# Stacked keys and doubled queries in the third network's attention, and norms moved inside the projections before them

### What is the reference?

```python
h = jnp.maximum(_layernorm(x, axis=-1), 0.0)
x = x + _L2_gnn_ref(h, edge_index, edge_attr_8, ...)   # third network
h = jnp.maximum(_layernorm(x, axis=-1), 0.0)
x = x + _L3_gnn_ref(h, edge_index, ...)                # fourth network
return x

# third network, on its input x (here h)
z = _layernorm(x, ln_att_g, ln_att_b)
q = (z @ Wq.T + bq).reshape(n, H, D)      # k and v alike
s = jnp.einsum('ehd,ehd->eh', q[src], k[dst]) / np.sqrt(D) + att_bias
alpha = segment_softmax(s, src)           # written out in the reference
agg = jax.ops.segment_sum(alpha[:, :, None] * v[dst], src, num_segments=n)
x = x + agg.reshape(n, C) @ Wo.T + bo
z = _layernorm(x, ln_ff_g, ln_ff_b)
return x + jax.nn.silu(z @ W1.T + b1) @ W2.T + b2

# fourth network
h = jax.nn.relu(x @ W1 + b1) @ W2 + b2
return h + jax.ops.segment_sum(h[col], row, num_segments=h.shape[0])
```

### What was edited?

Third network's attention: the high part of a head's 64 key rows and their low part are stacked into 128 rows (a DMA of GpSimd's moves the low part over to the other half of the partitions), the queries are doubled over both halves by DMA, tile by tile, and split into a high and a low part by ScalarE and VectorE. A score then is two F32R matmuls over 128 rows in place of one float32 matmul over 64. The odd heads' stack lies where x was, so x is saved to DRAM and loaded back at the end of the attention. The heads run in the order 1, 3, 5, 7, 0, 2, 4, 6.

The norms pre2 and z1 run in batches of 4, 4 and 2 tiles inside conv2, and their transposes stand between conv2's matmuls and the groups of qkv2. The norm pre3 and the projection r3 run in the same way inside down2, in banks 6 and 7. In conv3 the term of the bias is added to x before the last products. Weight buffers of the fourth network move to other places of the arena (not shown).

```diff
+HEAD_ORDER = [1, 3, 5, 7, 0, 2, 4, 6]
+STACK_ORDER = [(1, 0), (1, 1), (0, 0), (1, 2), (0, 1), (0, 2)]
...
+        STACKED = [QUERIES[0], [part(f"odd_{c}", aX + c * N, N) for c in range(KC)]]
...
-            t = at("conv2")
-            for i in range(NT):
-                wait(sp, S["x_upd"], t("x_upd"), i + 1)
-                load(xs_rows[i], X[:, i, :], "x_saved")
-            load(WV.raw, A["w2"][2], "w2_in")
...
+            for a, b in BATCHES:
+                t = at("conv2")
+                for i in range(a, b):
+                    wait(sp, S["x_upd"], t("x_upd"), i + 1)
+                    load(xs_rows[i], X[:, i, :], "x_saved")
+                t = at("pre2")
+                for i in range(a, b):
+                    wait(sp, S["pre_rows"], t("pre_rows"), i + 1)
+                    load(x2_rows[i], X[:, i, :], "x2_saved")
+            load(WV.raw, A["w2"][2], "w2_in")
...
+            wait(sp, S["s_done"], t("s_done"), BH * (NT - 1) + BH // 2)
+            load_tile(sp, X, x2_dram[:, :].rearrange("(t p) d -> p t d", p=P), "x_back")
...
+            def move_keys(k):
+                odd, j = STACK_ORDER[k]
+                a, n = CHUNKS[j]
+                to = 64 - 64 * odd
+                for c in range(KC):
+                    wait(gp, S["k_parts"], at("qkv2")("k_parts"), KC * k + c + 1)
+                    gp.dma_start(STACKED[odd][c][to:to + 64, a:a + n].bitcast(F32),
+                                 KEYS[1][c][64 * odd:64 * odd + 64, a:a + n].bitcast(F32)).then_inc(S[f"k_moved{odd}"], 16)
+            def double_queries(i):
+                if i >= 2:
+                    wait(gp, S["s_done"], at("att2")("s_done"), BH * (i - 1))
+                for half in range(2):
+                    for odd in range(2):
+                        gp.dma_start(T3[64 * half:64 * half + 64, :, 500 * (i % 2) + P * odd:500 * (i % 2) + P * odd + P],
+                                     T2[64 * odd:64 * odd + 64, :, i * P:(i + 1) * P]).then_inc(S[f"q_in{i % 2}"], 16)
+            for k in range(3):
+                move_keys(k)
+            gp.wait_ge(S["k_moved1"], 16 * KC * 2)
+            gp.wait_ge(S["k_moved0"], 16 * KC)
+            double_queries(0)
+            move_keys(3)
+            move_keys(4)
+            gp.wait_ge(S["k_moved1"], 16 * KC * 3)
+            gp.wait_ge(S["k_moved0"], 16 * KC * 2)
+            double_queries(1)
+            move_keys(5)
+            for i in range(2, NT):
+                double_queries(i)
...
+            def stacked_parts(t, k):
+                odd, j = STACK_ORDER[k]
+                a, n = CHUNKS[j]
+                rows = slice(64 * odd, 64 * odd + 64)
+                for c in range(KC):
+                    wait(v, S["k_hi"], t("k_hi"), KC * k + c + 1)
+                    v.tensor_tensor(KEYS[1][c][rows, a:a + n], T3[rows, c, a:a + n], STACKED[odd][c][rows, a:a + n].bitcast(F32), ALU.subtract).then_inc(S["k_parts"], 1)
+            def double_parts(t, i):
+                a = 500 * (i % 2)
+                for c in range(KC):
+                    wait(v, S["q_hi"], t("q_hi"), KC * i + c + 1)
+                    v.tensor_tensor(KEYS[1][c][:, a:a + 250], T3[:, c, a:a + 250], KEYS[1][c][:, a + 250:a + 500].bitcast(F32), ALU.subtract).then_inc(S["q_parts"], 1)
...
+            def second_conv(t, t_pre, t_norm, turn):
+                def again(k):
+                    a, b = BATCHES[k]
+                    for i in range(a, b):
+                        wait(v, S["pre_rows"], t_pre("pre_rows"), i + 1)
+                        o = v.bn_stats(BN[:, i, :], X[:, i, :])
+                    step(o)
+                    statistics(t_norm, k, a, b)
                 for i in range(NT):
+                    wait(v, S["upd_done"], t("upd_done"), i + 1)
+                    v.tensor_tensor(X[:, i, :], X[:, i, :], bank(i % 4), ALU.add).then_inc(S["x_upd"], 1)
+                    wait(v, S["x_upd"], t("x_upd"), i + 1)
+                    o = v.bn_stats(BN[:, i, :], X[:, i, :])
+                    if i == 2:
+                        low_part(WK, t, 0)
+                    if i in (3, 7):
+                        step(o)
+                        statistics(t_pre, i // 4, *BATCHES[i // 4], done="pre_stats")
+                        scales(t_pre, i // 4, *BATCHES[i // 4], root="pre_std", done="pre_rstd")
+                        again(i // 4)
+                    if i in (4, 8):
+                        scales(t_norm, i // 4 - 1, *BATCHES[i // 4 - 1])
+                    for d in {4: [0, 1], 5: [2], 6: [3], 8: [4]}.get(i, []):
+                        turn(d)
+                    if i == 5:
+                        low_part(WQ, t, 1)
+                step(o)
+                statistics(t_pre, 2, *BATCHES[2], done="pre_stats")
+                turn(LEAD)
+                scales(t_pre, 2, *BATCHES[2], root="pre_std", done="pre_rstd")
+                again(2)
...
+                    if stack_keys is not None:
+                        for k in {1: [0], 3: [1], 5: [2, 3], 7: [4]}.get(i, []):
+                            stacked_parts(t, k)
...
+                if stack_keys is not None:
+                    stacked_parts(t, 5)
+                    double_parts(stack_keys, 0)
...
+            def third_rows(t, t_norm, t_rows):
+                def hidden(c):
+                    wait(v, S["grp_done"], t_rows("grp_done"), c + 1)
+                    v.tensor_scalar(V[:, c, 0:256], bank(6 + c % 2, P, 256), 0.0, None, ALU.max).then_inc(S["out_d"], 1)
+                for i in range(NT):
+                    wait(v, S["res_in0"], t("res_in0"), 32)
+                    step(v.tensor_tensor(X[:, i, :], X[:, i, :], V[:, i, :], ALU.add))
+                    wait(v, S["upd_done"], t("upd_done"), i + 1)
+                    v.tensor_tensor(X[:, i, :], X[:, i, :], bank(i % 4), ALU.add).then_inc(S["x_upd"], 1)
+                    wait(v, S["x_upd"], t("x_upd"), i + 1)
+                    o = v.bn_stats(BN[:, i, :], X[:, i, :])
+                    if i in (3, 7, 9):
+                        step(o)
+                        statistics(t_norm, i // 4, *BATCHES[i // 4])
+                        scales(t_norm, i // 4, *BATCHES[i // 4])
+                    for c in {6: [0, 1], 7: [2], 8: [3]}.get(i, []):
+                        hidden(c)
+                for c in range(4, NT):
+                    hidden(c)
...
+                    if third and n % heads == 3 and n < steps - heads:
+                        double_parts(t, n // heads + 1)
...
-            update(at("conv2"), X, split_after={2: WK, 4: WQ})
+            turn = norm_turns(at("z1"), "affine")
             for k in range(2):
                 v.wait_ge(S[f"ct_saved{k}"], 32 * NT // 2)
-            norm(at("pre2"), X, "relu")
-            t = at("z1")
-            for i in range(NT):
-                wait(v, S["xn_ready"], t("xn_ready"), i + 1 - NT)
-                o = v.bn_stats(BN[:, i, :], X[:, i, :])
-            step(o)
-            turn = norm(t, X, "affine", in_parts=True)
-            qkv(at("qkv2"), 0.125, turn, cwr("z1"), True)
+            second_conv(at("conv2"), at("pre2"), at("z1"), turn)
+            qkv(at("qkv2"), 0.125, lambda d: turn(d) if d > LEAD else None, cwr("z1"), True, stack_keys=at("att2"))
             attention(at("att2"), BH, True)
             t = at("z2")
             turn = norm_turns(t, "affine")
-            update(at("wo2"), X, split_after={5: WU2[0], 7: WU2[1]}, norm_at=t, turn=turn)
+            update(at("wo2"), X, split_after={5: WU2[0], 7: WU2[1]}, norm_at=t, turn=turn, back=True)
             for d in range(LEAD, NT + 2):
                 turn(d)
             split(CWS[1], cwr("z2"))
-            update(at("down2"), X, residual=True)
+            third_rows(at("down2"), at("pre3"), at("r3"))
             v.wait_ge(S["ctd_in"], 32 * NT)
             for i in range(NT):
                 v.tensor_tensor(CTD[i][:, i * P:(i + 1) * P], CTD[i][:, i * P:(i + 1) * P], IDENT[0:P, 0:P], ALU.add).then_inc(S["dense_ready"], 1)
-            norm(at("pre3"), X, "relu")
-            t = at("r3")
-            for g in range(NT):
-                wait(v, S["grp_done"], t("grp_done"), g + 1)
-                v.tensor_scalar(V[:, g, 0:256], bank(g % 4, P, 256), 0.0, None, ALU.max).then_inc(S["out_d"], 1)
-            take_groups(at("prop3"), T2, 2)
             t = at("conv3")
             wait(v, S["gb_in"], t("gb_in"), 16)
+            wait(v, S["xn_ready"], t("xn_ready"))
+            for i in range(NT):
+                o = v.scalar_tensor_tensor(X[:, i, :], GB[:, 0, :], DEG1[:, i:i + 1], X[:, i, :], ALU.mult, ALU.add)
+            step(o)
+            take_groups(at("prop3"), T2, 2)
             for i in range(NT):
                 wait(v, S["upd_done"], t("upd_done"), i + 1)
-                step(v.tensor_tensor(X[:, i, :], X[:, i, :], bank(i % 4), ALU.add))
-                v.sem_inc(S["x_upd"], 1)
```

(147 more changed lines are left out.)

42 lines of the change are left out of this document (23 added, 19 removed).

### What did one profiled run look like?

One profiled execution on the slowest core, in us unless ns is written; L12 is line 12 of the kernel. 1 busy time (PEld: TensorE's weight loads), 2 busy tenths in 40 slices (PEclk: granted clock), 3 DMA queues, 4 the chain that ended last, 5 costly groups with the idle time before them and its releaser, 6 DMA issues.

```text
span 3284.7 us, 41413 instructions
## 1 busy us (share of the span) xinstructions
PE 2936.6 (89%) x16876; PEld 2335.3 (71%) x16876; DVE 1682.8 (51%) x3224; ACT 1098.8 (33%) x1576; POOL 781.6 (24%) x532
## 2 busy tenths in 40 slices
PE   2887539999999999999999999999968999999998
PEld 2786428977799777998788987554556777776744
DVE  7895226657455574555745547231242555555322
ACT  0013126643355442553425544111031333333310
POOL 4888840012234320244202441100000000000000
PEclk9999869999999999999999999999988999999999
DMA  7432269671011110111101124300123435522130
GB/s 225 76 59 33 20 118 326 217 223 48 20 33 34 41 48 15 36 34 30 54 7 43 34 55 112 91 16 13 54 65 86 107 77 123 123 68 76 34 90 31
DMA packets 127241, 245.83 MB, mean 75 GB/s; under 512 B 81750, under 2 KB 83975, under 8 KB 121325
## 3 DMA queue, kind: packets, MB, share of 16 engines
q1 hardware_dynamic: 29326, 152.37, 16.9%
q0 software_dynamic: 91648, 64.84, 10.2%
q10 hardware_dynamic: 6078, 25.97, 2.2%
HBM read 160.83 MB, written 87.59 MB: 76 GB/s over the span
## 4 chain that ended last, share of the span: by engine, by line
PE 68%; DVE 9%; POOL 9%; issue 6%; DMA 5%; ACT 3%; ACTq 0%; POOLq 0%; SPq 0%; DVEq 0%
PE banks L1672 11%; PE banks L1579 8%; PE banks L1662 6%; PE banks L1655 6%; PE banks L1748 5%; POOL cnt_odd L535 4%; PE banks L1588 4%; PE banks L1589 3%; PE banks L1590 3%; PE banks L1598 3%; PE banks L1599 3%; PE banks L1600 3%; POOL cnt_tab L535 3%; DVE arena L929 3%; DMA lc_tab<-arena 3%
## 5 line engine op out<-in xcount | busy, mean ns | idle before, releaser
L1672 PE MATMUL banks<-arena 125*125 125x128 f32 (+1 forms) x4800 | 561.4, 273 | 0.0
L1672 PEld LDWEIGHTS banks<-arena 125*125 125x125 f32 x4800 | 545.6, 189 | 0.0
L929 DVE CUSTOM_DVE_ANT_0 arena<-banks,arena 125x1250 f32<-125x1250 f32 x240 | 427.5, 1781 | 4.8 <-issue 4.7
L1662 PE MATMUL banks<-arena 125*125 125x125 f32 x2400 | 316.5, 280 | 110.5 <-ACT arena L1441 110.2
L560 POOL DMA_INDIRECT bia_tab<-arena x160 | 198.8, 1243 | 828.6 <-DVE arena L905 785.9
L1437 ACT ACTIVATE arena<-banks 125x750 f32<-125x750 f32 x240 | 190.9, 795 | 609.5 <-PE banks L1662 594.9
L1662 PEld LDWEIGHTS banks<-arena 125*125 125x125 f32 x2400 | 288.3, 192 | 136.0 <-ACT arena L1441 113.0
L1441 ACT ACTIVATE arena<-arena 125x1250 f32<-125x1250 f32 x240 | 320.8, 1337 | 78.4 <-DVE arena L932 77.9
L1579 PE MATMUL banks<-arena 128*125 128x512 f32 (+1 forms) x640 | 269.7, 572 | 2.6 <-DVE arena L745 1.0
L928 DVE MEMSET arena<- 125x1 f32 x240 | 14.2, 59 | 491.9 <-PE banks L1648 233.2
L555 POOL DMA_INDIRECT arena<-bia_tab,arena x160 | 201.2, 1258 | 144.3 <-DMA bia_tab<-arena 101.6
(11 more groups left out here) (254 smaller groups left out, 5112.1 us busy)
## 6 DMA issues: line engine op xcount, KB each, us to landing
bia_tab<-arena POOLq DMA_DIRECT2D x9, 5000.0 KB, 69.0
arena<-bia_tab SPq DMA_DIRECT2D x9, 4375.0 KB
arena<-in_w SPq DMA_DIRECT2D x32, 1024.0 KB, 5.1
arena<-lc_tab SPq DMA_DIRECT2D x30, 546.9 KB
arena<-key_dram SPq DMA_DIRECT2D x19, 500.0 KB, 4.1
cnt_tab<-arena ACTq DMA_DIRECT2D x1, 6187.5 KB, 29.4
cnt_odd<-arena ACTq DMA_DIRECT2D x1, 6187.5 KB, 44.8
cnt_tab<-cnt_odd POOLq DMA_DIRECT2D x10, 610.4 KB, 8.9
```

The lines of the kernel that those rows point to most:

```text
L929: v.tensor_tensor_reduce(out=pairs(PR[:, n % 2, :]), in0=halves(n % 2), in1=add, scale=1.0, scalar=-3.0e38, op0=ALU.add, op1=ALU.max, accu ...
L1662: o = pe.transpose(hv[:, j // 2, (j % 2) * P:(j % 2 + 1) * P], PR[:, n % 2, j * P:(j + 1) * P], IDENT[0:P, 0:P])
L1672: o = pe.matmul(bank(6 + i % 2)[:, h * dh:(h + 1) * dh], PT[:, n % 2, j * P:(j + 1) * P], V[:, j, h * dh:(h + 1) * dh], start=(j == 0), st ...
```

### What were the times without the change?

| what | value |
|---|---|
| median of 3 executions | 3276.26 us (3274.33 to 3290.82) |
| profiled execution: time, span | 3286.42 us, 3284.7 us |
| PE busy, share of the span | 2936.6 us, 89% |
| DVE, ACT, POOL busy | 51%, 33%, 24% |
| mean granted clock of TensorE | 0.968 |
| PE busy from 2600 to 2900 us, inside att2 | 97.6 to 98.0 of each 100 us |
| bias tables in the same stretch (2600 to 2700 us) | two transfers of 4375 KB each start and end within some 20 us |

### What happened to the run time?

The kernel now needs 2.9% less time.

The changed kernel takes 3189.07 us in the median of four executions (3180.84 to 3190.96), against 3279.95 us for the kernel before. The ratio is 0.9714, with a 95% interval of 0.9682 to 0.9746, so it is faster by 2.9%. The forecast was 3238 us.

The account below looks back on a forecast made before the run. TensorE was taken to bound the touched stages, save for gaps where it waits for a norm. Terms: 27 + 7 + 1 + 11 - 8 = 38 us off 3276, so 3238 us, with a range of 3212 to 3272 us.

Parts of the forecast that it names:

- The scores: Third network's attention: six F32R matmuls make 2.23 us a step against 2.37 us in float32, 11 us less in all.
- The norms inside conv2: Behind conv2, TensorE's idle time and low clock while pre2 and z1 run alone nearly all go: 27 us less.
- The norm and projection inside down2: Behind down2, 5.7 us of idle time and a clock of 0.56 go, less a short tail: 7 us less.
- Conv3's shorter steps: In conv3, shorter VectorE steps give 1 us.
- Against it: Third network's attention: query pieces held up between bias table packets, and a slower start behind the last key moves: 8 us lost.
- the prediction's strongest case for a slower kernel: Eight query transfers each land 8 to 10 us late, behind the bias load, x late too: 80 us more, 3310 us.

### Why the prediction had the right direction and the wrong size

The forecast was 3238 us with a range of 3212 to 3272 us; the kernel took 3189.07 us. The gain was 91 us by the medians and 38 were forecast. One term of the sum was mis-sized, and it is the main cause of the outcome.

**The scores (forecast: 11 us less, and 8 us lost for what goes with them; measured: 52 us less in all).** The prediction said that TensorE is full in the third network's attention, so its own work counts; this held. With float32 scores put back and the norms left where the change put them, the kernel took 3241.51 us, 52 us more. In the traces the steps themselves are worth 68 us: from the fourth group of transposes to the last product of that attention it is 453.6 us with float32 scores and 385.5 us with the stack. The wrong step was the price of an F32R product. The prediction multiplied the mean durations of the page, 385 and 359 ns, by six and had 2.23 us a step, against 2.37 us of busy time for float32. But the records of matmuls overlap, and the page of the profile says that their ends are modelled. A step of the first network's attention, in the trace of the kernel before, had shown it (start, length):

```profile
1402.02 0.40 PE L1648 MATMUL banks<-K_high,T_high 128*125 128x500 f32 x1
1402.25 0.39 PE L1646 MATMUL banks<-K_high,Q_high 128*125 128x500 f32 x1
1402.48 0.39 PE L1647 MATMUL banks<-T_low,Q_high 128*125 128x500 f32 x1
1402.71 0.40 PE L1648 MATMUL banks<-K_high,T_high 128*125 128x500 f32 x1
1402.94 0.28 PE L1646 MATMUL banks<-K_high,Q_high 128*125 128x250 f32 x1
1403.06 0.28 PE L1647 MATMUL banks<-T_low,Q_high 128*125 128x250 f32 x1
```

A product over 500 columns holds TensorE for 0.23 us and one over 250 columns for 0.12 us; the rest of each record lies over the next one. Four and two of them are 1.16 us, and 1.22 us were measured from the first product of a group to what follows it. The busy time per line did not help: the three lines of a score take turns, and each line's time overlaps the next line's. The float32 products are all of one line, so their busy time counts overlaps once, and its 2.37 us a step was near the 2.26 us that a group took. So the two sides were read in different measures. The loads of weights of the float32 scores give their distances in the kernel before:

```profile
2604.12 0.18 PEld L1655 LDWEIGHTS banks<-arena 64*125 64x125 f32 x1 [0.23 <-issue]
2604.54 0.18 PEld L1655 LDWEIGHTS banks<-arena 64*125 64x125 f32 x1 [0.24 <-issue]
2604.96 0.18 PEld L1655 LDWEIGHTS banks<-arena 64*125 64x125 f32 x1 [0.24 <-issue]
```

In float32 a product is two instructions (480 records for the 240 products of the attention), 0.42 us apart, so 500 columns cost 0.84 us, against 0.46 us for two F32R products that carry high and low parts. The Trainium skill ("Perfetto Trace Analysis", "Engine Utilization") gives TensorE's full rate as 307.2 G elements a second and half of it for FP32_LOW_HIGH. As estimates from that page, counting 128 elements to a column, 500 columns take 0.21 us at the full rate and 0.42 us at half of it. The trace agrees if F32R runs at the full rate and each float32 instruction at half, with 0.23 and 0.42 us, and it shows that a float32 product takes two such instructions.

Two runs show that this is the cause and not something that came with it. With a third F32R product in each score, the mean step grew by 0.569 us, from 4.928 to 5.497 us, which is close to the sum of the distances (0.58 us) and about half of the durations' sum (1.08 us). With one float32 product over the 128 stacked rows, the kernel took 3259.85 us (one execution), the group of scores 2.34 us and the step 5.89 us, where they are 2.33 and 5.88 us with 64 rows. So the filled rows alone save nothing; the type of the operands does, and the stack puts the key's two parts into one pass.

In a single step, of a saving of 1.04 us in the scores, 0.94 us reached the step: the rest of the step grew from 3.62 to 3.72 us, with a new wait of some 0.33 us for VectorE's eviction in front of the scores. As a mean of 71 steps, 1.00 us was saved.

**The norms inside conv2 (forecast: 27 us; measured: 24 us).** The idle time and the low clock were read from the right stretches. With the norms put back behind conv2 the kernel took 3212.89 us, 24 us more. In the traces 26.0 us are saved up to the first values, and 2.7 us are given back before the first scores, where the last splits of keys and queries stand. With the norms put back, 22.4 of the 26.0 us come back; the cause of the rest is not shown.

**The norm and projection inside down2 (forecast: 7 us; seen: 4.0 us in the traces of before and after).** In the trace after, TensorE still idles 1.6 and 2.6 us in the last two stretches of 10 us, from 3100 to 3120 us, at a clock of 1.00 where it had been 0.56. This part was not run by itself, so its share is read from the traces only. Conv3's shorter steps were put at 1 us, and 0.8 us is seen.

**Against it (forecast: 8 us lost; seen: 11.4 us at the start of the attention).** The prediction said that the short pieces of the queries would be held up between those of the bias tables, for a few us, spread over the tiles, and that the start of the attention would be slower. Only the start suffers. There the key moves and the second tile's queries are asked for while two bias tables load, and the queries land 14.7 to 26.0 us after they were issued. The start, up to the fourth group of transposes, takes 47.7 us; it takes 36.3 us with float32 scores, without any moves. The 41.8 us of the kernel before are a poorer measure, as its clock was at 0.50 for 30.7 us there and for 20.5 us in the kernel with float32 scores. With the second bias table held back until the moves are done, the start is 32.3 us, and the kernel took 3167.13 us. So what the moves cost at the start was mostly the second table's load beside them.

In the later tiles the queries are held up too, but it costs nothing. The four transfers of a tile are issued about 0.6 us apart, and the bias table 0.5 us behind the last of them. The first three land in 2.4 to 3.0 us, and the last one, which ScalarE needs as well, 8.7 to 10.2 us after its issue. From issue to landing, the first three and the last of one tile:

```profile
arena<-arena POOLq DMA_DIRECT2D x3, 125.0 KB, 2.8
...
arena<-arena POOLq DMA_DIRECT2D x1, 125.0 KB, 8.7
```

So the delay of 8 to 10 us that the prediction's strongest case for a slower kernel put on each of eight tiles was there. What it had wrong was the wait: ScalarE comes to these queries 4.7 to 6.2 us after they have landed. (Its sum does not come out either: 3238 and 80 us are 3318 us, not 3310.) The Trainium skill ("DMA: Bandwidth & Descriptors", "Queues, rings and completion order") says that each DMA engine takes turns between queues packet by packet and drains a whole packet before it switches. The traces agree in kind, with 2.4 us for queries that go ahead of a bias table and up to 26.0 us for those among its packets; they do not show the turns themselves. They count the 1,024 pieces of a tile's queries as 128 packets of 3,500 or 4,500 bytes.

x came back in time: from the last product of the attention to the end of down2's first tile, 113.9 us after and 114.1 us before, and 112.4 us in the kernel with float32 scores, which does not load x back.

The parts seen, 52, 24, 4 and 1 us, make 81 of the 91 us. The other 10 us are not settled. Some 5 us of them may be the clock at the start of the attention, which came back later in the trace of the kernel before; the rest is about what medians of the unchanged kernel differed by (3275.49, 3278.67 and 3279.95 us in three sets of executions).

### What carries over to other kernels?

Price a matmul by the distance between two starts in the order of time, in a stretch where TensorE waits for nothing; its mean duration holds time that lies over the next product as well, and busy times of lines that take turns overlap. A float32 product costs 0.84 us where an F32R one costs 0.23 us over 500 columns, so two F32R products over stacked high and low parts can win where the inner dimension fills only half of the rows and TensorE bounds the stage. The stack is not the whole of it: with a third F32R product in each score the step was 5.50 us, still below the 5.89 us of float32, so by these prices a plain split into three products would gain as well, some 0.4 us a step as an estimate from these two steps, without key moves or doubled queries; that kernel was not run. When small transfers feed the next stage, issue all of them well ahead of the large one, or hold the large one back for them: a lead of 0.5 us did not save the last of four. Judge them by the last one to land, not by their median.

### What did the runs show of the hardware?

In float32 the number of rows has no price: a group of scores over 128 rows took 2.34 us and one over 64 rows 2.33 us. A transfer of 125 KB between partitions landed in 2.4 us when it was issued some 2 us ahead of a bias load of some 5 MB, in 8.7 to 10.2 us when it was issued 0.5 us ahead, and in up to 26.0 us when it was issued behind it. TensorE's clock fell to 0.50 after it had stood still behind conv2, and was 1.00 there, from 2370 to 2420 us, once the norms no longer stopped it. At the start of the attention it was 0.50 again from 2480 to 2490 us, behind the wait for the first exponentials that the kernel before has too, and from 2510 to 2520 us, behind the wait for the queries.
